# Row-tiled scores in bursts of two steps, routing of the first half inside attention, and a place for every expert's weights

### What does this kernel compute?

```python
# x, ctx: (8, 128, 128); 16 heads of 64; 16 experts of 128 x 128, top 4
h = layernorm(x)
q, k, v = split_heads(h @ Wq), split_heads(ctx @ Wk), split_heads(ctx @ Wv)
dots = where(causal, -max, where(mask, -max, q @ k.T * 64 ** -0.5))
x = x + merge_heads(softmax(dots) @ v) @ Wo + bo
h = layernorm(x)
logits = h @ gate_w.T
sel = top_k(logits + expert_bias, 4)
g = scatter(softmax(logits[sel]))                 # (tokens, 16)
swiglu = lambda w1, w2, w3: (silu(h @ w1.T) * (h @ w3.T)) @ w2.T
x = x + swiglu(sw1, sw2, sw3) + sum(g[:, e:e+1] * swiglu(w1[e], w2[e], w3[e]) for e in range(16))
```

### What was edited?

Each score matmul now contracts over the 64 rows of its own head: four matmuls of 128 columns in a step instead of two of 256, the even head from partitions 0 to 63 and the odd from 64 to 127, into two banks. Scores of two steps are made together, at every even step. k_sb loses its zeros, so that one copy by VectorE takes a unit of keys. The probabilities' transposes use one bank instead of two, which frees a bank, and the loops over pairs are unrolled. Routing of the first half of the tokens takes place from step 17 to step 24, and its gates are stored then. All 17 experts' weights have a place of their own; GpSimd makes both parts of the first eight at steps 4 to 16 and 24 to 26, and the other nine are split between the units, the high part on ScalarE one pair of units ahead. The units begin with eight experts on the first half. Units 0 and 1 make their upward products inside the last four steps, and the gates lie in a ring of eight. In the expert stage VectorE makes the low part of unit k after the product of unit k + 1.

```diff
-    AHEAD = 4
-    SLOTS = 5
-    UNIT_ORDER = [(0, 0), (1, 0), (0, 1), (2, 0), (3, 0), (4, 0), (1, 1), (2, 1), (3, 1)]
-    for e in range(5, E + 1):
-        UNIT_ORDER += [(e, 0), (e - 1, 1)]
-    UNIT_ORDER += [(E, 1)]
+    RING = 8
+    OWN, EARLY = 12, 8
+    UNIT_ORDER = [(e, 0) for e in range(EARLY)] + [(0, 1)]
+    for e in range(EARLY, E + 1):
+        UNIT_ORDER += [(e, 0), (e - EARLY + 1, 1)]
+    UNIT_ORDER += [(e, 1) for e in range(E - EARLY + 2, E + 1)]
...
+    EARLY_W_STEPS = [*range(4, 17), 24, 25, 26]
+    ROUTER_STEP = 19
...
-        k_sb = sb("k_sb", [P, CHUNKS, 2, 2, T])
+        k_sb = sb("k_sb", [P, CHUNKS, 2, T])
...
+        w_own_h = sb("w_own_h", [P, OWN, 3, P], F32R)
+        w_own_l = sb("w_own_l", [P, OWN, 3, P], F32R)
...
+        gates_all = sb("gates_all", [P, RING, HALF])
...
+        scores_ps, probs_t_ps, mixed_ps, q_ps, k_ps, u_ps = bank[0:2], bank[2], bank[4], bank[5], bank[6], bank[7]
+        h1_ps, y_ps, h3_ps, acts_ps = bank[0:2], [bank[3], bank[2]], bank[5:7], [bank[7], bank[4]]
...
+            def early_high_part(e):
+                if e == 0:
+                    pool.wait_ge(w_loaded, 16)
+                nc.gpsimd.tensor_copy(w_h(e), w_raw[:, e]).then_inc(early_high_made, 1)
+            def early_low_part(e):
+                pool.wait_ge(early_high_made, e + 1)
+                nc.gpsimd.tensor_tensor(w_l(e), w_raw[:, e], f32(w_h(e)), ALU.subtract).then_inc(w_low_made, 1)
...
+                if t in EARLY_W_STEPS:
+                    i = EARLY_W_STEPS.index(t)
+                    if i % 2 == 0:
+                        early_high_part(i // 2)
+                    else:
+                        early_low_part(i // 2)
...
-                freed, last_half = UNIT_ORDER[max(k - 2, 0)]
-                if last_half == 1 and freed + SLOTS <= E:
-                    w_low_part(freed + SLOTS)
+                if k % 2 == 1 and EARLY + k // 2 <= E:
+                    w_low_part(EARLY + k // 2)
...
+                if t == ROUTER_STEP + 3:
+                    route_exps(0)
+                if t == ROUTER_STEP + 5:
+                    take_gates(0)
+                if t == ALL_STEPS - 3:
+                    silu_of(0)
+                if t == ALL_STEPS - 2:
+                    silu_of(1)
+                    acts_high_part(0)
+
+
...
+            for k in range(5, WORK_UNITS - 2):
+                if k % 2 == 1 and EARLY + k // 2 + 1 <= E:
+                    w_high_of(EARLY + k // 2 + 1)
                 acts_high_part(k)
                 silu_of(k + 2)
...
-            def take_k(j, n, both=True):
+            def take_k(j, n):
                 dve.wait_ge(k_made, n + 1)
-                for o in range(2 if both else 1):
-                    rows = slice(HEAD_DIM * o, HEAD_DIM * (o + 1))
-                    last = nc.vector.tensor_copy(k_sb[rows, 2 * j:2 * j + 2, :, o, :], k_ps[rows].rearrange("p (c b t) -> p c b t", c=2, b=2))
-                last.then_inc(k_ready, 1)
+                nc.vector.tensor_copy(k_sb[:, 2 * j:2 * j + 2].rearrange("p c b t -> p (c b t)"), k_ps[:]).then_inc(k_ready, 1)
...
-                dve.wait_ge(scores_made, t + 1)
+                dve.wait_ge(scores_made, t + 1 if t < LEAD else t // 2 * 2 + 2)
...
+                if t == ROUTER_STEP - 1:
+                    split_ln2(0)
+                if t == ROUTER_STEP:
+                    route_logits(0)
+                if t == ROUTER_STEP + 1:
+                    route_pick(0)
+                if t == ROUTER_STEP + 2:
+                    route_rank(0)
+                if t == ROUTER_STEP + 3:
+                    route_shift(0)
+                if t == ROUTER_STEP + 4:
+                    route_weights(0)
+                if t == ROUTER_STEP + 7:
+                    split_ln2(1)
+                if t == ALL_STEPS - 2:
+                    make_acts(0)
...
             norm_batch(B - 1, 1)
+            make_acts(1)
+            acts_low_part(0)
             split_ln2(2)
             route_logits(1)
-            acts_low_part(0)
             route_pick(1)
+            make_acts(2)
+            acts_low_part(1)
             route_rank(1)
+            make_acts(3)
+            acts_low_part(2)
             route_shift(1)
+            make_acts(4)
+            acts_low_part(3)
             route_weights(1)
-            for k in range(1, WORK_UNITS):
+            for k in range(5, WORK_UNITS):
                 make_acts(k)
-                acts_low_part(k)
+                acts_low_part(k - 1)
+            acts_low_part(WORK_UNITS - 1)
...
-                    pe.wait_ge(masked, t - 1)
+                    pe.wait_ge(masked, t if t < LEAD else t // 2 * 2)
                 for c in range(2):
                     j = 2 * g + c
-                    last = nc.tensor.matmul(scores_ps[s % 2][:, c * 2 * T:(c + 1) * 2 * T], q_sb[:, j, bb * T:(bb + 1) * T],
-                                            k_sb[:, j, bb].rearrange("p o t -> p (o t)"), start=True, stop=True)
+                    for o in range(2):
+                        rows = slice(HEAD_DIM * o, HEAD_DIM * (o + 1))
+                        last = nc.tensor.matmul(scores_ps[o][:, (s % 2 * 2 + c) * T:(s % 2 * 2 + c + 1) * T], q_sb[rows, j, bb * T:(bb + 1) * T],
+                                                k_sb[rows, j, bb, :], start=True, stop=True)
                 last.then_inc(scores_made, 1)
...
+                if t > 0:
+                    pe.wait_ge(probs_t_ready, t)
                 for i in range(GH):
-                    last = nc.tensor.transpose(probs_t_ps[s % 2][:, i * T:(i + 1) * T], probs[:, s % 4, i, :], ident[:])
+                    last = nc.tensor.transpose(probs_t_ps[:, i * T:(i + 1) * T], probs[:, s % 4, i, :], ident[:])
...
+            def step(t):
+                p, s = t // STEPS, t % STEPS
+                if t + 1 < ALL_STEPS:
+                    turn_probs(t + 1, s + 1)
+                if t % 2 == 0 and t + LEAD < ALL_STEPS:
+                    for ahead in (LEAD, LEAD + 1):
+                        scores(t + ahead, s + ahead, p + (s + ahead) // STEPS)
+                if p < PAIRS - 1:
+                    for j in range(UNITS):
+                        if QSTEP[j] == s:
+                            make_q(j, p + 1, (p + 1) * UNITS + j)
+                        if KSTEP[j] == s:
+                            make_k(j, p + 1, (p + 1) * UNITS + j)
+                mix(t, s, p)
+                if t + 4 < ALL_STEPS:
+                    make_u(t + 4, s + 4, 2 * p + (s + 4) // GROUPS)
+                if t == ROUTER_STEP - 2:
+                    turn_ln2(0)
+                if t == ROUTER_STEP - 1:
+                    pe.wait_ge(router_loaded, 32)
+                    pe.wait_ge(ln2_raw, 1)
+                    make_logits(0, 4)
+                if t == ROUTER_STEP + 5:
+                    pe.wait_ge(logits_taken, 1)
+                    turn_gates(0)
+                if t == ROUTER_STEP + 6:
+                    pe.wait_ge(k_ready, PAIRS * UNITS)
+                    turn_ln2(1)
+                if t == ALL_STEPS - 4:
+                    pe.wait_ge(gates_t_ready, 1)
+                    open_y(0, 4)
+                    pe.wait_ge(masked, ALL_STEPS)
+                    pe.wait_ge(ln2_low, 2)
+                    pe.wait_ge(q_ready, PAIRS * UNITS)
+                    up_h1(0)
+                    up_h3(0)
+                if t == ALL_STEPS - 3:
+                    up_h1(1)
+                if t == ALL_STEPS - 2:
+                    up_h3(1)
+            for t in range(ALL_STEPS):
+                step(t)
             down(0)
             up_h1(2)
             up_h3(2)
             up_h1(3)
+            pe.wait_ge(probs_t_ready, ALL_STEPS)
+            turn_ln2(2)
             up_h3(3)
+            pe.wait_ge(ln2_raw, 3)
+            make_logits(4, 8)
+            for k in range(4, WORK_UNITS):
+                if k == EARLY:
+                    pe.wait_ge(ln2_low, 3)
                 up_h1(k)
                 up_h3(k)
+                if k < 7:
+                    down(k - 3)
+                if k >= 6:
+                    down(k - 2)
+                if k == 6:
+                    pe.wait_ge(logits_taken, 2)
+                    turn_gates(1)
+                if k == EARLY:
+                    pe.wait_ge(gates_t_ready, 2)
+                    open_y(4, 8)
             for k in range(WORK_UNITS - 2, WORK_UNITS):
                 down(k)
```

More of the change, by code:

```diff
@@ L52, in xattn_moe_program @@
     UNITS = CHUNKS // 2
-    QSTEP, KSTEP = [1, 2, 4, 5], [0, 1, 3, 5]
+    QSTEP, KSTEP = [1, 2, 3, 5], [1, 3, 4, 5]
     HALF = 512
@@ L67, in xattn_moe_program @@
     assert WORK_UNITS == 2 * (E + 1) and len(UNIT_OF) == WORK_UNITS
+    GATED_UNITS = [unit for unit in UNIT_ORDER if unit[0] > 0]
     GATED_BEFORE = [sum(e > 0 for e, n in UNIT_ORDER[:k]) for k in range(WORK_UNITS + 1)]
+    EARLY_W_STEPS = [*range(4, 17), 24, 25, 26]
+    ROUTER_STEP = 19
+    assert len(EARLY_W_STEPS) == 2 * EARLY
```

(203 more changed lines are left out.)

267 lines of the change are left out of this document (42 added, 225 removed).

### What does the profiler show before the change?

One profiled execution on the slowest core, in us unless ns is written; L12 is line 12 of the kernel. 1 busy time (PEld: TensorE's weight loads), 2 busy tenths in 40 slices (PEclk: granted clock), 3 DMA queues, 4 the chain that ended last, 5 costly groups with the idle time before them and its releaser, 6 DMA issues.

```text
span 231.2 us, 4218 instructions
## 1 busy us (share of the span) xinstructions
PE 213.9 (93%) x1198; PEld 178.1 (77%) x1198; DVE 144.0 (62%) x579; ACT 154.1 (67%) x445; POOL 114.3 (49%) x123
## 2 busy tenths in 40 slices
PE   5689799999999999999999999569999999999993
PEld 5669679999999999999999988447676776677771
DVE  4639967365583655836658798964556555655662
ACT  3247778878978789787897977356475645665562
POOL 6618523234243342433427473224777777688660
PEclk9999999999999999999999999979999999999999
DMA  5970079000000000000000000501953333432002
GB/s 164 207 210 0 4 235 344 4 0 1 0 0 0 0 0 0 0 0 0 0 0 6 1 3 6 181 0 33 288 210 127 121 91 108 127 127 52 0 0 91
DMA packets 11758, 15.85 MB, mean 69 GB/s; under 512 B 1088, under 2 KB 6720, under 8 KB 11744
## 3 DMA queue, kind: packets, MB, share of 16 engines
q1 hardware_dynamic: 11600, 15.55, 22.8%
q10 hardware_dynamic: 144, 0.13, 0.2%
HBM read 15.09 MB, written 0.59 MB: 68 GB/s over the span
## 4 chain that ended last, share of the span: by engine, by line
PE 46%; POOL 15%; DVE 15%; issue 12%; DMA 6%; ACT 4%; SPq 0%; POOLq 0%; DVEq 0%
POOL gated L370 11%; PE bank L931 10%; PE bank L949 8%; PE bank L878 6%; PE bank L880 6%; PE bank L879 6%; PE bank L939 5%; DMA w_raw<-wo 4%; DVE bank L853 3%; POOL wk_hl L375 3%; ACT b_h L523 2%; DVE normed L579 2%; PE bank L885 2%; DVE probs L628 1%; DMA k_sb<-gates_scratch 1%
## 5 line engine op out<-in xcount | busy, mean ns | idle before, releaser
L317 POOL TENSOR_TENSOR probs<-probs,row_inv 128x512 f32<-128x512 f32 x32 | 33.4, 1043 | 62.2 <-DVE row_inv L637 62.2
L416 ACT ACTIVATE probs<-probs,row_min 128x128 f32<-128x128 f32 x128 | 49.5, 394 | 0.0
L370 POOL TENSOR_TENSOR gated<-silu,k_sb 128x512 f32<-128x512 f32 x32 | 41.0, 1298 | 14.9 <-ACT silu L517 12.1
L878 PE MATMUL bank<-normed_h,wq_hl 128*128 128x512 f32 (+2 forms) x100 | 41.3, 413 | 0.6 <-DVE bank L853 0.2
L523 ACT ACTIVATE b_h<-bank 128x512 fp32r<-128x512 f32 x34 | 20.3, 598 | 27.9 <-DVE bank L853 27.9
L857 DVE TENSOR_TENSOR b_l<-bank,b_h 128x512 fp32r<-128x512 f32 x34 | 23.5, 691 | 24.3 <-ACT b_h L523 24.3
L879 PE MATMUL bank<-normed_l,wq_hl 128*128 128x512 f32 (+2 forms) x100 | 36.7, 367 | 0.0
L628 DVE CUSTOM_DVE_ANT_0 probs<-bank,bias 128x128 f32<-128x128 f32 x128 | 29.5, 286 | 9.4 <-issue 6.5
L949 PE MATMUL bank<-u,probs_t 128*128 128x128 f32 x256 | 33.8, 275 | 0.0
L931 PE MATMUL bank<-k_sb,q_sb 128*128 128x256 f32 x128 | 33.2, 382 | 0.3 <-DVE k_sb L611 0.3
L949 PEld LDWEIGHTS bank<-u,probs_t 128*128 128x128 f32 x256 | 32.0, 191 | 0.5
(11 more groups left out here) (124 smaller groups left out, 399.0 us busy)
## 6 DMA issues: line engine op xcount, KB each, us to landing
k_sb<-gates_scratch SPq DMA_DIRECT2D x32, 256.0 KB, 3.3
w_raw<-experts SPq DMA_DIRECT2D x1, 3264.0 KB, 11.9
w_raw<-wq SPq DMA_DIRECT2D x2, 256.0 KB, 5.1
w_raw<-wk SPq DMA_DIRECT2D x2, 256.0 KB, 6.1
w_raw<-wv_t SPq DMA_DIRECT2D x1, 512.0 KB, 6.7
w_raw<-wo SPq DMA_DIRECT2D x2, 256.0 KB, 7.8
out_t<-out_sb SPq DMA_DIRECT2D x2, 256.0 KB, 2.0
x_sb<-x SPq DMA_DIRECT2D x1, 384.0 KB, 8.0
```

The source lines that it names most:

```text
L317: nc.gpsimd.tensor_tensor(at, at, over(row_inv[:, s % 2], T), ALU.mult).then_inc(probs_ready, 1)
L370: nc.gpsimd.tensor_tensor(gated[:, k % 2, :], silu[:, k % 2, :], gates_all[:, e % AHEAD, n, :], ALU.mult).then_inc(gated_done, 1)
L416: last = nc.scalar.activation(at, at, ACT.Exp, scale=-1.0, bias=row_min[:, s % 2, h:h + 1], accum_out=row_sum[:, s % 2, h:h + 1])
L878: nc.tensor.matmul(out, w_hi, m_hi, start=start, stop=False)
```

### How long did it take before?

| | us |
|---|---|
| median of three runs | 231.37 (231.35 to 232.11) |
| the profiled execution's own time | 233.05 |
| its span in the profile | 231.2 |
| TensorE busy | 213.9 (93%), 1198 matmuls |
| ScalarE busy | 154.1 (67%) |
| VectorE busy | 144.0 (62%) |
| GpSimd busy | 114.3 (49%) |
| mean granted TensorE clock | 0.993 of full |

### What happened to the run time?

Change in run time: +2.0%.

The changed kernel takes 237.06 us (median of 4 runs, 235.65 to 239.88) against 231.74 for the kernel before beside it. The ratio is 1.020, with a 95% interval of 1.015 to 1.025: slower by 2.0%. The profiled execution took 236.28 us, with a span of 234.5 against 231.2 and a mean granted clock of 0.975 against 0.993.

The account below looks back on a forecast made before the run. TensorE was taken to set the pace in attention. Gains of 8.5 us from scores, 8 from the transition and 3 from the units, less 3 for routing and early splits, make 16 of 231.4: 215 us, range 207 to 225.

Parts of the forecast that it names:

- Eight steps of attention save 2.8 us, three pairs 8.5.: Attention: overlapping row halves cut a step's scores to 0.45 us; eight steps save 2.8 with ScalarE's order fixed, three pairs 8.5.
- the sum had set 3 us aside: Attention steps: 3 us taken off the summed gains for routing and early splits in the way of the steps.
- attention ended near 138 us: Step 24 scores near 115 us; its eight steps, with upward products of units 0 and 1, end near 138.
- Most of the wait behind attention goes, some 8 us.: Behind attention: routing inside attention, ready weights and eight first-half units remove most waiting, some 8 us with units already begun.
- A unit takes 2.15 us: Expert stage: 2.15 us a unit, not 1.96, as TensorE's downward product waits for VectorE's late low part; thirty-two take 69.
- The strongest way to a slower kernel: Row halves don't overlap, full-half row switches cost time, GpSimd's casts hold up normalisation: 233 us; chance of slower 0.05.

### Why 215 us was forecast and 237 came

The kernel got slower because VectorE now makes the low part of each unit behind the product of the next one. With that alone undone, from unit 4 on, the kernel took 230.3 us instead of 237.1 (0.987 of the kernel before instead of 1.020), and with that alone put into the kernel before it took 248.3 us instead of 232.1. A second order of work took the gain that was forecast behind attention: the first units' gate product and low part stand behind the last batch's norm. With those alone moved ahead the kernel took 231.4 us (0.995). So either edit takes the loss back, but only the first undoes something that the change brought in. The order behind attention is in part older: in the kernel before, unit 1's product stood behind the whole routing of the second half, 9.5 us behind unit 0's. With both mended the kernel took 223.4 us, 3.5% faster than the kernel before. So the other parts of the change, together, are a gain; they weren't run one by one.

- *Eight steps of attention save 2.8 us, three pairs 8.5.* The mechanism was right and the size was wrong. The row halves do overlap: a step's scores cost 0.55 us instead of 0.87, where 0.45 was estimated. But eight steps went from 28.8 to only 27.6 us. The scores got 2.6 us shorter and the steps 1.2. Behind each of the four bursts the next work takes 0.2 us longer than in the kernel before (a mix 1.09 instead of 0.89), which gives 0.8 back. And in the one step without new queries and keys that has no burst, TensorE waits 0.28 us for ScalarE's copy of u, and its next matmul takes 0.50 instead of 0.23. The third pair took 29.5 us from mix to mix, since it carries the first half's routing, for which the sum had set 3 us aside. That attention ended near 138 us, as forecast, comes from errors that cancelled: the score burst of step 24 came at 117.2 us instead of 115, and from there to the last mix's end it took 21 us instead of 23.
- *Most of the wait behind attention goes, some 8 us.* This step failed, and it was the larger one in us: unit 2's product was put near 140 us and came at 152.5. I counted the gates, the weights and the first-half order as the conditions, and they were met. I hadn't followed the program order of VectorE and GpSimd between step 31 and unit 3. TensorE waited 3.9 us for unit 0's low part and 3.0 us for unit 2's product, and behind the first wait it was granted the lower of its two clock levels, 1.2 GHz: its matmuls of 512 columns then start 0.43 us apart instead of 0.23, up to 147 us. With unit 1's gate product and unit 0's low part moved ahead of the last batch's norm the first wait was gone, the granted clock from 140 to 150 us was 1.00 instead of 0.66, and the kernel was 5.7 us faster by its ratio.
- *A unit takes 2.15 us: 1.96 as in the last units before, and 0.2 for the downward product that waits for the late low part.* This is the step that made the kernel slower. The wait was named and undersized, as it was priced alone and not as part of a ring, a closed chain of waits: silu, gate product, the product of unit k + 1, the low part of unit k, the last third of its downward product and h1 of unit k + 3 close in 4.64 us for two units, so 2.32 a unit. From unit 12 to unit 33 that is 48.5 us where 2.15 a unit gives 45.2. From unit 2 to unit 12 it was 27.9 us where 2.15 gives 21.5, and the ring has a part in that too: with the low part at once, units 5 to 12 took 16.1 us instead of 18.5. Without the late low part two units took 4.20 us with a weight split between them and 4.18 without, against 4.66 and 3.93 in the kernel before. So from unit 12 to unit 33 the other changes to the units were worth 0.16 us a unit (2.08 instead of 2.25), and the late low part took more than that (2.31).
- *The strongest way to a slower kernel was the row halves failing, with GpSimd's weight splits in the way of the norms: 233 us.* The kernel did get slower, but not in this way: the halves overlap, and eight steps of attention are 1.2 us shorter. One of my own terms had pointed to the true way, the low part that waits for the next product, which I priced at 0.2 us a unit.
- *What stays open.* The best version here, 223.4 us, is 8 us above the forecast, and its units 0 to 12 take 35.4 us where twelve at 2.1 would take 25. Reordering VectorE moved the waiting place, from unit 2 to unit 3 and, in another kernel, from unit 3 to units 5 and 6, without any gain (231.4 and 231.8 us; 223.4 and 224.9). Each time it is the second half's routing, or the split beside it, that an engine has ahead in its program, among them ScalarE's exponential. Whether moving that exponential would win the time, or the chain from the last batch to its gates sets it, wasn't tried. And at 2.1 us a unit TensorE has no wait left, so the steady part may gain nothing more from reordering.

### What carries over to other kernels?

Before work of unit k is put behind work of unit k + 1 on one engine, write down the ring: what the second needs, how long that takes, and who waits for the first. A decoupling that frees a unit from one chain (product, high part and low part, 2.0 us a unit) can tie it to a longer one (4.64 us for two units, 2.32 each). And where two stages meet, list each engine's program order across the seam: an engine that is idle in the page may still hold the one small piece that the next stage starts with, and here the idle TensorE paid a second time in its clock.

### What the hardware did that I had not expected

VectorE's layer norm of one batch, 0.34 us long elsewhere in the same trace, took 1.28 us at 140.13. It ran beside GpSimd's product of 1.26 us from 140.06 and ended at 141.41, 0.09 us after it. A small addition of the routing shows the same: 1.00 us at 149.67 beside GpSimd's product of 149.31, and 0.23 us at 103.92, where GpSimd rests. The low parts, which read one input from a PSUM bank, don't: in the kernel with the low part at once, one took its usual 0.69 us at 191.06, inside GpSimd's product of 190.52 to 191.82. The Trainium skill, page "GPSIMD Engine Reference", section "Key points", says that GpSimd shares its SBUF interfaces with VectorE and that instructions in a two-port mode or with two SBUF inputs contend. The trace agrees for the addition, which has two SBUF inputs, and for the low parts, which have one. The layer norm has one tensor input, and no run here shows which of the two conditions it meets. The trace shows besides that the short operation can last until the long one has ended.

The row halves aren't free to enter and leave. The eight matmuls of a mix take 0.89 us, and 1.09 where they stand right behind a score burst (61.15 against 64.80). In the kernel before, with all scores on full rows, they take 0.89 behind a burst too (86.37). The Trainium skill, page "TensorEngine Tiling (Array Packing)", section "Key Properties", says that a change of tiling mode drains TensorE and that different tiles work in parallel. The trace agrees with both, with about 0.2 us for the one and 0.55 instead of 0.87 us a step for the other.
